# A graph network on one core: three preparation parts made beside the message loop, the degree store moved, the first sums kept in PSUM

**Profile.** The page is one execution under the profiler, slowest core; times in us unless marked ns, Lnnn a source line. Parts: engine busy times, 40 slices in busy tenths (PEclk is TensorE's granted clock), DMA queues, the critical chain, the costliest instruction groups (busy, mean ns, idle before and its releaser), DMA issues. The chain is left out here.

```text
span 4806.9 us, 75745 instructions
## 1 busy us (share of the span) xinstructions
PE 2514.3 (52%) x19163; PEld 1792.6 (37%) x19164; DVE 2568.8 (53%) x5215; ACT 651.7 (14%) x1473; POOL 2689.1 (56%) x2730
## 2 busy tenths in 40 slices
PE   0133333333306623666666665356666666666798
PEld 0023333333305522454454544234444444444232
DVE  8641111111118865677777777556666666666201
ACT  0001111111104410111111111001111111111000
POOL 0037777777745522777777776076666666663000
PEclk9955555555555555556655666566655666655899
DMA  0133334333315523555555554043333333332744
GB/s 21 38 124 125 123 124 130 126 125 125 117 31 110 107 40 87 142 141 146 141 145 142 142 145 107 7 109 96 98 96 98 97 96 97 98 98 63 279 170 166
DMA packets 532993, 537.41 MB, mean 112 GB/s; under 512 B 213790, under 2 KB 370324, under 8 KB 532618
## 3 DMA queue, kind: packets, MB, share of 16 engines
q1 hardware_dynamic: 243738, 289.81, 19.9%
q0 software_dynamic: 81072, 115.82, 11.0%
q10 hardware_dynamic: 208000, 130.01, 8.8%
HBM read 377.41 MB, written 159.59 MB: 112 GB/s over the span
## 5 line engine op out<-in xcount | busy, mean ns | idle before, releaser
L1381 POOL DMA_INDIRECT rows<-nodes_xl,id_slot x832 | 846.7, 1018 | 559.7 <-issue 247.5
L1381 POOL DMA_INDIRECT rows<-nodes_kv,id_slot x832 | 846.0, 1017 | 339.8 <-issue 251.3
L638 POOL DMA_INDIRECT msg_by_src<-message,place_slot x832 | 833.4, 1002 | 342.8 <-issue 253.0
L599 PE MATMUL picked<-X,hotT 128*128 x1664 | 374.5, 423 | 675.2 <-issue 391.0
L1736 PE MATMUL counts_p<-hot_blocks 128*128 128x128 bf16 x2080 | 540.3, 412 | 312.4 <-DVE running_counts L1577 308.4
L599 PEld LDWEIGHTS picked<-X,hotT 128*128 128x128 f32 x1664 | 360.6, 331 | 689.1 <-issue 689.1
L1577 DVE SCALAR_TENSOR_TENSOR running_counts<-running_counts,same_block,counts_p 128x128 f32<-128x128 f32 x1040 | 357.9, 344 | 351.9 <-PE counts_p L1736 249.4
L560 DVE TENSOR_TENSOR message<-picked,w_dst 128x512 f32<-128x512 f32 x104 | 71.9, 692 | 847.5 <-ACT message L612 839.0
L1780 PE MATMUL sums<-parts,hot 128*128 128x68 bf16 (+1 forms) x4992 | 324.1, 251 | 319.5 <-DVE parts L1561 319.5
L1736 PEld LDWEIGHTS counts_p<-hot_blocks 128*128 128x128 bf16 x2080 | 281.0, 148 | 481.9 <-DVE running_counts L1577 334.0
L1780 PEld LDWEIGHTS sums<-parts,hot 128*128 128x128 bf16 x4992 | 312.9, 169 | 362.3 <-issue 362.3
(11 more groups left out here) (349 smaller groups left out, 3777.9 us busy)
## 6 DMA issues: line engine op xcount, KB each, us to landing
adjacency<-running_counts ACTq DMA_DIRECT2D x1040, 64.0 KB
loc_all<-loc_by_cell SPq DMA_DIRECT2D x104, 512.0 KB
hotT<-hotT_by_step SPq DMA_DIRECT2D x208, 256.0 KB, 2.9
hot<-hot_by_step SPq DMA_DIRECT2D x208, 256.0 KB, 3.0
blocks<-adjacency SPq DMA_DIRECT2D x40, 1280.0 KB, 11.4
hot_by_step<-hot ACTq DMA_DIRECT2D x104, 256.0 KB, 2.0
hotT_by_step<-hotT ACTq DMA_DIRECT2D x104, 256.0 KB, 2.2
rows<-msg_by_src SPq DMA_DIRECT2D x312, 68.0 KB
```

The source lines that it names most:

```text
L599: ins = nc.tensor.matmul(picked[:, s, 2 * q + g, :], hotT[:, s, 2 * q + g, :], X[:, bass.ds(n, 1), :].rearrange("p a c -> p (a c)"), start ...
L638: pool.indirect_dma_start(out=msg_dram, out_offset=bass.IndirectOffsetOnAxis(ap=ids[:, s, t:t + 1], axis=0), in_=rows[:, s, t, :], in_offs ...
L1381: pool.indirect_dma_start(out=rows[:, j, t, :], out_offset=None, in_=table, in_offset=bass.IndirectOffsetOnAxis(ap=ids[:, j, t:t + 1], axis=0)
```

**Old kernel.**

| what | value |
|---|---|
| median of 3 runs | 4808.26 us (4806.68 to 4810.16) |
| the profiled execution's own time | 4808.72 us |
| its span in the profile | 4806.9 us |
| busy: PE, PEld (weight load) | 2514.3 us (52%), 1792.6 us (37%) |
| busy: DVE (VectorE), ACT (ScalarE), POOL (GpSimd) | 2568.8 us (53%), 651.7 us (14%), 2689.1 us (56%) |
| DMA | 537.41 MB, mean 112 GB/s |
| granted TensorE clock, mean | 0.615 of full speed |

**Computes.**

```python
edge_index = stack([src, dst]); row, col = edge_index
# layer 0: every edge carries exp(-weight) * x[dst]; summed per src node
msgs = exp(-edge_weight)[:, None] * x[col]
x = layernorm(x + segment_sum(msgs, row, 3125))
# layers 1 and 2: attention (softmax over the edges of each dst), layer 3: mean over neighbours
...
deg = clip(segment_sum(ones, row, 3125), 1.0, None)   # used in layer 3
```

**Modification.** Three parts are moved. The softmax tables (the end of `rows_by_cell`), the whole of `window_links` and the staircase by `src` become pieces of `messages`: VectorE runs the tables after round 0 of the message loop (a round is four steps), the links after round 1, the staircase after round 2, and those rounds are unrolled. The staircase by `src` no longer loads the last key of each group from the sorted messages; it takes the end of each `src` tile, kept by `rank`. The store of the degrees leaves its own block and is issued inside `block_staircase`. `aggregate` is written anew: sums stay in PSUM over the whole loop, at a column that TensorE reads per cell, VectorE makes the third bf16 part and the local index in GpSimd's place, and GpSimd has no work there. The bodies of the moved parts are otherwise the same.

```diff
+        src_ends = sbuf("src_tile_ends", [P, NT])        # in rank:
+                        step(nc.vector.tensor_tensor(src_ends[:], upto[:], total[:], ALU.add))
...
-        def rows_by_cell():            # the tables leave it
+        def rows_by_cell(L, K, past, ends_window):
...
-        def window_links():
+        def later_parts(c, K, L, past, ends_window):
+            def load(sp):              # next_loc and the tile keys, as before
...
+            def turn_stairs(sp):
+                sp.wait_ge(k_made, 1)
+                    sp.dma_start(k_dram["src"].rearrange("(b p) -> p b", p=P), k_i[:]).then_inc(put, 16)
+                    sp.dma_start(n_dram["src"].rearrange("(b p) -> p b", p=P), n_i[:]).then_inc(put, 16)
+                sp.wait_ge(put, 32)
...
+            def stairs(dve):
+                step(v.tensor_scalar(at_end[:], cell[:], float(GROUP), float(GROUP - 1), ALU.mult, ALU.add))
+                step(v.tensor_tensor(over[:], at_end[:].unsqueeze(2).to_broadcast([P, CB, NT]),
+                                     src_ends[:].unsqueeze(1).to_broadcast([P, CB, NT]), ALU.is_ge))
+                step(v.tensor_reduce(last[:], over[:], AX.X, ALU.add))
...
         def messages(...):             # SyncE
-                    with sp.Fori(0, STEPS // NS) as i:
+                    loads(0)
+                    later["load"](sp)
+                    loads(1)
+                    later["keep_tables"](sp)
+                    loads(2)
+                    loads(3)
+                    later["turn_stairs"](sp)
+                    with sp.Fori(4, ROUNDS) as i:
+                        loads(i)
+                    later["all_kept"](sp)
                                        # VectorE
                     round_of(0)
-                    with dve.Fori(1, STEPS // NS) as i:
+                    later["tables"](dve)
+                    round_of(1)
+                    later["links"](dve)
+                    round_of(2)
+                    later["stairs"](dve)
+                    with dve.Fori(3, ROUNDS) as i:
                         round_of(i)
                                        # TensorE: rounds 0 to 2 unrolled, the two small products between
...
-        def aggregate(order, acc, cols, stream=None, weights=None, extra=None, ends=None):
+        def aggregate(acc, cols, ends):
+                nothing = sbuf("nothing", [P, 512], BF16, ctx=c)
+                sums = psum("sums", [P, 4 * 512], c)
...
+                def load(eng, engine, i, s, cells):     # SyncE three of a step's four loads, ScalarE one
+                    J = i * RS + s
+                    if not known(J, RS):
+                        eng.wait_ge(left_made, J - (RS - 1))
+                        eng.wait_ge(ends_taken, J - (RS - 1))
+                        eng.wait_ge(located, J - (RS - 1))
...
                 def _(act):
-                    act.wait_ge(ready, 1)
+                    for s in range(4):
+                        load(act, EngineType.Activation, 0, s, [BODY - 1])
...
                 def _(dve):
-                    clear(nc.vector.memset(accs[:], 0.0))
+                    clear(v.memset(nothing[:], 0.0))
+                    ...                                  # nine small operations that make n2_src
                     def step(i, s):
+                        v.tensor_tensor(loc_h[:, s, :]..., rows[:, s, :, D + 1]..., cells, ALU.subtract)
+                        v.tensor_tensor(left[:, r, :, :], rows[:, r, :, 0:cols], parts[:, r, 0, :, :], ALU.subtract)
+                        v.tensor_tensor(hot[:, s, :, :], lane_h[:], loc_h[:, s, :]..., ALU.is_equal)
+                        v.tensor_tensor(parts[:, r, 2, :, :], left[:, r, :, :], parts[:, r, 1, :, :], ALU.subtract)
-                        u, r = behind(i, s, 5)
-                        if exists(u):
-                            add(u, r)
-                    last(nc.vector.tensor_tensor(accs[:, 0, :, :], accs[:, 0, :, :], accs[:, 1, :, :], ALU.add))
-                    last(nc.vector.tensor_tensor(accs[:, 2, :, :], accs[:, 2, :, :], accs[:, 3, :, :], ALU.add))
-                    last(nc.vector.tensor_tensor(acc[:, :, 0:cols], accs[:, 0, :, :], accs[:, 2, :, :], ALU.add))
+                    dve.wait_ge(closed, 1)
+                    for b in range(4):
+                        m = min(7, NT - 7 * b)
+                        clear(v.tensor_copy(acc[:, 7 * b:7 * b + m, 0:cols], sums[...]))
...
                 def _(pe):
+                    for b in range(4):
+                        nc.tensor.matmul(sums[:, b * 512:(b + 1) * 512], nothing[:, 0:P], nothing[:], start=True, stop=False)
                     def step(i, s):
-                        pe.wait_ge(added[s], i + 1)
+                        ns = several(n2_src[0:1, bass.ds(J * BODY, BODY)], EngineType.PE, N2_BOUND)
+                        for b, n in enumerate(ns):
+                            for t in (2 * b, 2 * b + 1):
+                                for m in range(3):
+                                    ins = nc.tensor.matmul(sums[:, bass.ds(n, cols)], hot[:, s, :, t], parts[:, s, m, t, :],
+                                                           start=False, stop=False)
...
         def block_staircase():         # SyncE, after the loads of the last ends
+                        sp.dma_start(deg_dram.rearrange("(t p) -> p t", p=P), deg[:]).then_inc(deg_kept, 16)
...
+                    sp.wait_ge(deg_kept, 16)             # its last wait
...
-            rows_by_cell()
-            window_links()
-            messages()
-        staircase("src", msg_dram.rearrange("(k e) r -> k (e r)", e=GROUP)[:, ...])
+            rows_by_cell(L, K, past, ends_window)
+            messages(K, L, past, ends_window)
-        aggregate("src", acc, D + 1, ends=ends_src)
+        aggregate(acc, D + 1, ends_src)
...
-            store([(deg_dram.rearrange("(t p) -> p t", p=P), deg[:])])
```

More of the change, by code:

```diff
@@ L245, in _, with staircase @@
                                          stop=True).then_inc(summed, 1)
-        def staircase(order, keys):
+        rows_in = [min(P, CELLS - b * P) for b in range(CB)]
+        def staircase(keys):
+            order = "dst"
             with ExitStack() as c, nc.Block() as block:
@@ L420, in _ @@
                     step(v.tensor_copy(loc_h[:].rearrange("p j t -> p (j t)"), loc[:]))
[L421 to L439, removed]
                 @block.tensor
@@ L450, in _ @@
                         nc.tensor.transpose(pT[i % 4][:, 0:m], frm, ident[:m, :m]).then_inc(turned, 1)
-        def window_links():
[L455 to L503, removed]
-                        step(v.tensor_scalar(sevens[:, 1, :], n_c[:], k, None, ALU.is_ge))
-                        step(v.tensor_tensor(sevens[:, 0, :], sevens[:, 0, :], sevens[:, 1, :], ALU.add))
-                    step(v.tensor_scalar(n_c[:], n_c[:], 72.0, None, ALU.mult))
-                    step(v.scalar_tensor_tensor(n_c[:], sevens[:, 0, :], 8.0, n_c[:], ALU.mult, ALU.add))
-                    step(v.tensor_copy(n2_row[:], n_c[:]))
-                    dve.wait_ge(edges_spread, 1)
-                    step(v.tensor_scalar(linked[:], spread[:, 0:WINDOWS], part[:], None, ALU.is_equal))
-                    step(v.tensor_scalar(unlinked[:], linked[:], -1.0, 1.0, ALU.mult, ALU.add))
-                @block.tensor
-                def _(pe):
-                    pe.wait_ge(edges_made, 1)
-                    nc.tensor.matmul(spread[:, 0:WINDOWS], ones[0:1, :], edge[:], start=True, stop=True).then_inc(edges_spread, 1)
@@ L520, in messages @@
+        def messages(K, L, past, ends_window):
             with ExitStack() as c, nc.Block() as block:
@@ L534, in messages, with loads @@
                 loc_flat = loc_dram[0:CELLS, :].rearrange("(a c) e -> a (c e)", a=1)
+                later = later_parts(c, K, L, past, ends_window)
+                ROUNDS = STEPS // NS
                 @block.sync
                 def _(sp):
-                    with sp.Fori(0, STEPS // NS) as i:
+                    def loads(i):
                         for s in range(NS):
@@ L591, in _, with picks @@
                         pe.sem_inc(products[s], 1)
-                    with pe.Fori(0, STEPS // NS) as i:
+                    def picks(i):
                         for s in range(NS):
@@ L602, in _ @@
                             ins.then_inc(products[s], 1)
+                    picks(0)
+                    picks(1)
+                    later["spread_edges"](pe)
+                    picks(2)
+                    later["spread_stairs"](pe)
+                    with pe.Fori(3, ROUNDS) as i:
+                        picks(i)
                 @block.scalar
@@ L656, in aggregate @@
                 LOOPS = STEPS // RS
-                n_extra = 0 if extra is None else extra.shape[2]
-                rows = sbuf("rows", [P, RS, TB, MSG if by_group else D], ctx=c)
-                mixed = rows if by_group else sbuf("mixed", [P, RS, TB, cols], ctx=c)
```

(169 more changed lines are left out.)

249 lines of the change are left out of this document (159 added, 90 removed).

**Effect.** The edit saved 2.5% of the run time.

The kernel after takes 4692.12 us (median of 8 runs, 4685.64 to 4695.94), the one before 4809.77 us beside it (8 runs): 117.7 us less, a ratio of 0.9754 with a 95% interval of 0.9743 to 0.9764. The profiled execution of after took 4696.62 us with a span of 4694.8 us; so the two profiled spans differ by 112.1 us, and it is these 112.1 us that the traces can account for.

The account below looks back on a forecast made before the run. The prediction took the stages to follow each other, with room in the message loop and loads bounding the sums; 53 + 37 + 16 + 9 - 2 = 113 us less gave 4695 us, between 4665 and 4712 us.

Parts of the forecast that it names:

- 53 and 37 us: Ahead of the message loop and behind it: tables and links leaving save 53 us, the staircase by source 37 us.
- The degree store: Between node arithmetic and block staircase: VectorE's 17.80 us idle shrinks to a block change of about 1.5 us, saving 16 us.
- the up to 30 us that the forecast kept open: Loop of sums: if the loads wait for something that the rewrite frees, up to 30 us more go.
- the 9 us for the end of the loop of sums: Three folds of 1.85 us and a five-step lag's drain become four copies and a two-step lag, saving 9 us.
- stay as they are: Loop of sums: the loads bound it at 2.6 us a step and are unchanged, so freeing GpSimd and VectorE brings nothing.
- the room term: Message loop: moved parts are shorter than GpSimd's four queued steps, about 42 us, so taking them in costs 2 us.
- The way to slower: Loop of sums: column reads and VectorE's operations stop overlapping, 2.6 to about 4.8 us a step, 229 us more; slower 0.03.

**Why the prediction was right.**

The forecast was 4695 us, 113 us less, by a sum of stretches that leave the row of stages; 4692.12 us were measured, 117.7 us less, and the traces account for 112.1 us of it.

**The main cause.** Tables, window links and the staircase by source no longer stand between stages but run on VectorE inside the message loop, which does not get longer. That took 53.5 us ahead of the loop's first scatter (it moved from 302.47 to 248.93 us) and 36.8 us behind its last one (45.6 us to the next stage became 8.8 us). With these moves alone the kernel took 4722.8 us where the one before took 4817.6 us: 94.8 us of the change. The forecast had 53 and 37 us, read as the distance between the last instruction ahead of the stretch and the first behind it.

**Room in the message loop.** The forecast charged 2 us for taking the work in, because GpSimd holds four steps of scatters, about 42 us, in its queue while VectorE is busy elsewhere. The three pieces took 20.7, 18.7 and 15.4 us, and the loop's length was 1085.8 us before and 1084.5 us after, so nothing was paid. That the bound is the queue and not VectorE's idle time on the whole was shown by doing all three parts in one piece: 54.2 us of work, GpSimd idle for 27.3 us, the loop at 1110.0 us, and the time 93.0 us below the kernel before in place of 117.7 us.

**The degree store.** Forecast 16 us; from the end of the sums to the block staircase 17.4 us went, and moving the store alone brought 16.5 us (4801.1 against 4817.6 us). Of VectorE's wait of 17.80 us ahead of the block staircase 0.96 us were left, where the forecast left 1.5 us for a block change. The forecast said that the store would be waited for behind longer work; the block staircase took 71.6 us with it and without it.

**The loop of sums: its bound was read rightly.** The forecast said that the arrival of rows bounds the loop, so that freeing GpSimd and VectorE brings nothing there. It brought nothing: from the first load to the last arrival the loop took 272.3 us before and 277.8 us after, and with the new sums alone the kernel was 0.11% slower, so the up to 30 us that the forecast kept open for loads freed by the rewrite were not there. Dividing a step's four loads two and two between SyncE and ScalarE, in place of three and one, cut that loop to 221.4 us and the kernel to 4633.55 us: the bound was SyncE's rate of issue, which the rewrite had left at three loads a step. In the traces of before and after SyncE goes from instruction to instruction through the whole loop with no gap above 0.36 us, 0.37 to 0.38 us for each issue. The forecast said "loads" and did not say which part of them.

**The term that was mis-sized** is the 9 us for the end of the loop of sums. The drain itself shortened by 8.4 us, from 17.8 to 9.4 us, as estimated. But the term rested on loads that "stay as they are", and they did not quite: 5.5 us were lost over the 104 steps, and the stage gained 3.1 us. One cause is probably one register operation more per step on SyncE, the engine that sets the pace (0.03 us of a step in the trace): with the semaphores kept per slot, which removes it, the loop took 274.4 us. That would be some 3 of the 5.5 us, by a single trace; the rest was not found. It is luck that the sum still came within 1 us of the 112.1 us: of the 5.9 us missing here, 4.7 were made up by the room term (1.3 us gained, not 2 us paid) and by the store (17.4 us, not 16).

**The way to slower** (TensorE's column reads and VectorE's four operations no longer overlapping, 4.8 us a step, a figure for which no row was given) did not happen: the step stayed at 2.7 us, and it took 2.1 us with the loads divided two and two, with the same reads and operations in it.

The 5.5 us between the 117.7 us of the timed runs and the 112.1 us of the two profiled ones are the distance of those two executions from their medians: after's lies 4.5 us above (4696.62 us) and before's 1.1 us below (4808.72 us). Not settled is why the later stages, untouched, differed by up to 14 us between executions of different kernels on one chip.

**What to carry to other kernels.**

When a stage between two barriers depends only on early results, its price is the whole distance between its neighbours, and inside a loop that waits for a queue it can cost nothing; but each piece must be shorter than what the queue still holds, so cut the work and spread it over rounds. Where every engine of a loop waits for arrivals, look at who issues the transfers before taking work off the engines: a load moved from a busy issuer to one with time brought 57 us where a rewrite of the arithmetic brought 3. On the engine that sets the pace, count register operations too: taking one out of each step went with a loop some 3 us shorter out of 278 us.

**What the runs showed of the hardware.**

In the loop of sums the issue of transfers was the bound while the DMA engines were busy for only 0.55 of the time (the loop ran at 104 GB/s, and at 133 GB/s and 0.69 once a third of SyncE's loads were issued by ScalarE). An issue took SyncE 0.37 to 0.38 us in all these runs, and reading three group numbers into registers 0.67 us. The Trainium skill, on the page "DMA: Bandwidth & Descriptors", section "Issuing engines are not separate DMA queues", says that issuing on several engines saves only the sequencer's time, "which is usually small relative to the DMA itself". The trace agrees that it is that time that is saved, but it was not small here: 56 of 278 us.

VectorE's comparison that makes the one-hot tiles of the sums took 1185 ns on average while GpSimd worked beside it on the same stage, and 684 ns when GpSimd had nothing to do there (the first two rows are groups of the kernel before, 1485 to 1700 us, the third is one of the kernel after, 1393 to 1590 us):

```profile
L832 DVE TENSOR_TENSOR hot<-lane_hot,loc_h 128x1024 bf16<-128x1024 bf16 x82 | 97.2, 1185 | 23.8 <-DVE accs L820 15.5 <-POOL loc_h L743 8.3
L734 POOL TENSOR_TENSOR parts<-left,parts 128x520 bf16<-128x520 f32 x82 | 96.9, 1182 | 0.0
...
L863 DVE TENSOR_TENSOR hot<-lane_hot,loc_h 128x1024 bf16<-128x1024 bf16 x75 | 51.3, 684 | 0.0
```

The kernel before shows it by itself at the start of its loop: the first four comparisons took 0.68 to 0.69 us, and the next, which ran beside GpSimd's subtraction (L734), 1.60 us.

```profile
1447.76 0.68 DVE L832 TENSOR_TENSOR hot<-lane_hot,loc_h 128x1024 bf16<-128x1024 bf16 x1
...
1450.20 1.19 POOL L734 TENSOR_TENSOR parts<-left,parts 128x520 bf16<-128x520 f32 x1
...
1450.34 1.60 DVE L832 TENSOR_TENSOR hot<-lane_hot,loc_h 128x1024 bf16<-128x1024 bf16 x1 [1.29 <-POOL loc_h L743]
```

The longer comparison was off the path as long as the loads set the pace. With the loads divided, a step of 2.1 us holds VectorE's four operations of about 0.7, 0.7, 0.7 and 0.2 us, whose records overlap a little; whether the old arithmetic would have had room in such a step wasn't tried.
